# Expert slots in segments of 64, and expert products on 64-column groups

**Trace summary.** One profiled execution on the slowest core, in us unless ns is written; L12 is line 12 of the kernel. 1 busy time (PEld: TensorE's weight loads), 2 busy tenths in 40 slices (PEclk: granted clock), 3 DMA queues, 4 the chain that ended last, 5 costly groups with the idle time before them and its releaser, 6 DMA issues.

```text
span 587.8 us, 10628 instructions
## 1 busy us (share of the span) xinstructions
PE 517.1 (88%) x3814; PEld 453.0 (77%) x3814; DVE 245.2 (42%) x623; ACT 116.7 (20%) x242; POOL 215.5 (37%) x342
## 2 busy tenths in 40 slices
PE   6937998989998699999869989999887899999990
PEld 5525597989998699999726966666587799999980
DVE  5502323434417623332552146555257333333324
ACT  2201311212201022222002314433311122222210
POOL 4304006667722345553391000000021555556530
PEclk8787999999999989999979779999999999999995
DMA  8993008786433111110304419993030111111115
GB/s 230 206 216 110 1 7 256 195 202 198 101 89 105 29 33 41 42 43 27 98 0 126 127 44 257 264 231 84 1 108 2 35 41 42 41 41 42 36 33 167
DMA packets 48245, 58.09 MB, mean 99 GB/s; under 512 B 5180, under 2 KB 39902, under 8 KB 48193
## 3 DMA queue, kind: packets, MB, share of 16 engines
q1 hardware_dynamic: 41108, 44.54, 29.3%
q0 software_dynamic: 5856, 12.00, 7.4%
q10 hardware_dynamic: 1232, 0.89, 0.6%
HBM read 43.54 MB, written 13.86 MB: 98 GB/s over the span
## 4 chain that ended last, share of the span: by engine, by line
PE 66%; DMA 9%; DVE 9%; SPq 6%; issue 4%; POOL 4%; ACT 0%; POOLq 0%; DVEq 0%
PE bank L757 15%; PE bank L745 10%; PE bank L746 10%; DMA gather<-x_rows,fetch_row 5%; PE bank L901 5%; SPq L323 4%; PE bank L922 4%; PE bank L670 3%; PE bank L861 3%; PE bank L678 3%; PE bank L937 2%; PE bank L872 2%; PE bank L823 2%; POOL y_rows L491 1%; PE bank L801 1%
## 5 line engine op out<-in xcount | busy, mean ns | idle before, releaser
L599 ACT ACTIVATE hidt<-bank 128x384 f32<-128x384 f32 (+1 forms) x122 | 55.0, 451 | 248.5 <-PE bank L746 248.5
L745 PE MATMUL bank<-xt,arena 96*128 96x128 f32 x456 | 89.2, 277 | 1.0 <-DVE xt L1155 1.0
L746 PE MATMUL bank<-xt,arena 97*128 97x128 f32 x456 | 88.9, 276 | 0.0
L757 PE MATMUL bank<-w,hidt 128*128 x456 | 86.1, 326 | 0.0
L491 POOL DMA_INDIRECT y_rows<-gather,store_row x61 | 73.7, 1208 | 29.6 <-POOL store_row L489 25.4
L481 POOL DMA_INDIRECT gather<-x_rows,fetch_row x61 | 65.1, 1068 | 46.4 <-POOL fetch_row L478 40.3
L678 PE MATMUL bank<-ident 128*128 128x128 f32 x548 | 70.2, 287 | 5.6 <-POOL token_at L451 3.9
L745 PEld LDWEIGHTS bank<-xt,arena 96*128 96x128 f32 x456 | 71.7, 193 | 1.5 <-DVE xt L1155 1.5
L757 PEld LDWEIGHTS bank<-w,hidt 128*128 128x128 f32 x456 | 72.5, 190 | 0.0
L678 PEld LDWEIGHTS bank<-ident 128*128 128x128 f32 x548 | 66.9, 200 | 6.4 <-POOL token_at L451 3.9
L746 PEld LDWEIGHTS bank<-xt,arena 97*128 97x128 f32 x456 | 69.8, 193 | 0.0
(11 more groups left out here) (168 smaller groups left out, 684.4 us busy)
## 6 DMA issues: line engine op xcount, KB each, us to landing
w<-in_w_b SPq DMA_DIRECT2D x16, 576.0 KB
w<-in_w_d SPq DMA_DIRECT2D x16, 576.0 KB
arena<-in_fc SPq DMA_DIRECT2D x16, 384.0 KB
x_rows<-xn SPq DMA_DIRECT2D x20, 192.0 KB, 3.0
xn<-y_rows SPq DMA_DIRECT2D x12, 192.0 KB, 3.3
q_rows<-w SPq DMA_DIRECT2D x3, 768.0 KB, 4.3
arena<-q_rows SPq DMA_DIRECT2D x24, 96.0 KB, 4.2
gather<-y_rows SPq DMA_DIRECT2D x8, 192.0 KB, 3.9
```

Of the source, the lines that this page charges most:

```text
L599: act.activation(hidt[u][:, n * per:(n + 1) * per, :], h_ps[u][n][:, 0:per * P].rearrange("p (k t) -> p k t", t=P), ACT.Gelu).then_inc(s.h ...
L745: pe.matmul(o, s.tile_w[u][0:CH, 0, f], xt[u][0:CH, 0, :], start=True, stop=False)
L746: last = pe.matmul(o, s.tile_w[u][0:CH + 1, 1, f], xt[u][0:CH + 1, 1, :], start=False, stop=True)
L757: last = pe.matmul(y_banks[u][:, 0:C], hidt[u][:, k, :], s.w_out[:, ds(e, 1), k, :], start=(k == 0), stop=(k == s.chunks - 1))
```

**Old kernel.**

- median of 3 runs: 588.81 us (585.45 to 591.45)
- profiled execution: 589.68 us, span 587.8 us
- TensorE products busy: 517.1 us (88%)
- VectorE, GpSimd, ScalarE busy: 245.2, 215.5, 116.7 us
- mean granted TensorE clock: 0.948 of full speed
- second-layer products of A, first to last: 85.6 to 167.5 us
- second-layer products of B and D, first and last: 211.5 and 571.3 us
- window of D, 470 to 490 us: TensorE busy 20.00 us, VectorE 7.29, ScalarE 3.95, GpSimd 11.74
- chain that ended last: TensorE 66%, DMA 9%, VectorE 9%

**Reference program.**

```python
x = x + moe_A(norm(x))      # 8 experts, top 2, 192 -> 512 -> 192, plus a gated shared expert
x = x + moe_B(norm(x))      # 8 experts, top 1, 192 -> 768 -> 192
x = x + attention(norm(x))  # 12 heads of 16, positions added to the scores
x = x + moe_D(norm(x))      # 8 experts, top 2, 192 -> 768 -> 192
# one expert:
h = gelu(x @ W1[e] + b1[e])
y = h @ W2[e] + b2[e]
```

**Change tried.** Slots are handed out in segments of 64, and a tile holds two segments that may belong to two experts: 20 tiles in A, 12 in B, 20 in D. The contraction is split 128 and 65 instead of 96 and 97. Each first-layer product becomes four, by segment (64 moving columns) and by group of 64 stationary columns. Each second-layer product becomes two, one for each segment; the second segment's layer is first copied into a buffer by ScalarE. VectorE copies two first layers for a tile and adds two biases. The transposes become four products with the identity, on 64-column groups, one of which makes the row of ones. The weights come in three transfers for each expert instead of two.

```diff
+SEG = P // 2
+REST = C - P
+SEGS = TOKENS // SEG
 def slot_tiles(choices):
-    return (choices * TOKENS - E) // P + E
+    segments = (choices * TOKENS - E) // SEG + E
+    return (segments + 1) // 2
...
-                    sp.dma_start(s.w_in[CH:CH + 1, 1, :, :], a[up_bias].rearrange("(o e) f -> o e f", o=1)).then_inc(s.weights, 16)
+                    sp.dma_start(s.w_in[REST:REST + 1, 1, :, :], a[up_bias].rearrange("(o e) f -> o e f", o=1)).then_inc(s.weights, 16)
                     sp.dma_start(s.bias, a[down_bias].rearrange("(o e) d -> o e d", o=1).broadcast_to([P, E, C])).then_inc(s.weights, 16)
                 for e in some:
-                    sp.dma_start(s.w_in[0:CH, :, e, :], a[up][e].rearrange("(c p) f -> p c f", p=CH)).then_inc(s.weights, 16)
+                    sp.dma_start(s.w_in[:, 0, e, :], a[up][e][0:P, :]).then_inc(s.weights, 16)
+                    sp.dma_start(s.w_in[0:REST, 1, e, :], a[up][e][P:C, :]).then_inc(s.weights, 16)
                     sp.dma_start(s.w_out[:, e, :, :], a[down][e].rearrange("(k p) d -> p k d", p=P)).then_inc(s.weights, 16)
...
+            second_expert = act.alloc_register("act_second_expert")
+
+            def take_out(s, j):
+
+                act.reg_load(second_expert, expert_of[0:1, ds(2 * j + 1, 1)])
+                e = act.snap(second_expert, min_val=0, max_val=E - 1)
+                if j >= 2:
+                    act.wait_ge(s.y_ps, j - 1)
+                act.activation(s.tile_out[j % 2], s.w_out[:, ds(e, 1), :, :].rearrange("p o k c -> p (o k) c"),
+                               ACT.Copy).then_inc(tile_out_in, 1)
+
             def experts(s):
+                act.wait_ge(s.expert_of, 1)
+                act.wait_ge(s.weights, 16 * WEIGHT_LOADS)
+                act.wait_ge(s.in_rows, 16 * GROUPS * s.choices)
+                take_out(s, 0)
                 for j in range(s.tiles):
                     gelu_tile(s, j, j % 2)
+                    if j + 1 < s.tiles:
+                        take_out(s, j + 1)
...
-                transpose_rows(xs[j % DEPTH], x_ps[u]).then_inc(s.tile_xt_ps, 1)
+                src, dst = xs[j % DEPTH], tile_x_ps[u]
+                pe.matmul(dst[0:SEG, 0, :], src[:, 0:SEG], ident[:, :], start=True, stop=True)
+                pe.matmul(dst[SEG:P, 0, :], src[:, SEG:P], ident[:, :], start=True, stop=True)
+                pe.matmul(dst[SEG:P, 1, :], ones_col[:, :], ident[:, :], start=True, stop=True)
+                pe.matmul(dst[0:SEG, 1, :], src[:, P:C], ident[:, :], start=True, stop=True).then_inc(s.tile_xt_ps, 1)
             def load_expert(j, u):
-                pe.reg_load(expert_reg[u], expert_of[0:1, ds(j, 1)])
+                pe.reg_load(expert_reg[u], expert_of[0:1, ds(2 * j, 1)])
...
-                    f, o = slice((n * per + k) * P, (n * per + k + 1) * P), h_ps[u][n][:, k * P:(k + 1) * P]
-                    pe.matmul(o, s.tile_w[u][0:CH, 0, f], xt[u][0:CH, 0, :], start=True, stop=False)
-                    last = pe.matmul(o, s.tile_w[u][0:CH + 1, 1, f], xt[u][0:CH + 1, 1, :], start=False, stop=True)
+                    for half in range(2):
+                        own = slice(half * SEG, (half + 1) * SEG)
+                        for c, rows in ((0, P), (1, REST + 1)):
+                            for g in range(2):
+                                f = (n * per + k) * P + g * SEG
+                                last = pe.matmul(h_ps[u][n][g * SEG:(g + 1) * SEG, k * P + half * SEG:k * P + (half + 1) * SEG],
+                                                 s.tile_w[u][half][0:rows, c, f:f + SEG], xt[u][0:rows, c, own],
+                                                 start=(c == 0), stop=(c == 1))
                 last.then_inc(s.h_ps, 1)
...
+                if n == 0:
+                    pe.wait_ge(tile_out_in, tiles_before[s.name] + j + 1)
                 pe.wait_ge(s.hidt, 2 * j + n + 1)
                 per = s.chunks // 2
                 for k in range(n * per, (n + 1) * per):
-                    last = pe.matmul(y_banks[u][:, 0:C], hidt[u][:, k, :], s.w_out[:, ds(e, 1), k, :],
+                    pe.matmul(y_banks[u][0:SEG, 0:C], hidt[u][:, k, 0:SEG], s.w_out[:, ds(e, 1), k, :],
+                              start=(k == 0), stop=(k == s.chunks - 1))
+                    last = pe.matmul(y_banks[u][SEG:P, 0:C], hidt[u][:, k, SEG:P], s.tile_out[u][:, k, :],
                                      start=(k == 0), stop=(k == s.chunks - 1))
...
-                link(dve.tensor_tensor(over[:, :, :], count_ps.rearrange("p (e o) -> p e o", o=1).broadcast_to([P, E, NT]),
-                                       tile_at[:, 0:NT].rearrange("p (o t) -> p o t", o=1).broadcast_to([P, E, NT]), ALU.is_gt))
-                link(dve.tensor_reduce(n_tiles[:, :], over[:, :, :], AX.X, ALU.add))
+                link(dve.tensor_tensor(over[:, :, :], count_ps.rearrange("p (e o) -> p e o", o=1).broadcast_to([P, E, SEGS]),
+                                       seg_at[:, :].rearrange("p (o t) -> p o t", o=1).broadcast_to([P, E, SEGS]), ALU.is_gt))
+                link(dve.tensor_reduce(n_segs[:, :], over[:, :, :], AX.X, ALU.add))
...
             def take_layer(s, j, u, first):
-                dve.reg_load(tile_expert[u], expert_of[0:1, ds(j, 1)])
-                e = dve.snap(tile_expert[u], min_val=0, max_val=E - 1)
+                for half in range(2):
+                    dve.reg_load(tile_expert[u][half], expert_of[0:1, ds(2 * j + half, 1)])
                 if not first:
-                    dve.wait_ge(s.weights, 16 * (2 + 2 * E))
                     dve.wait_ge(s.h_ps, 2 * j - 2)
-                for c in range(2):
-                    rows = CH + c
-                    dve.tensor_copy(s.tile_w[u][0:rows, c, :], s.w_in[0:rows, c, ds(e, 1), :].rearrange("p o f -> p (o f)"))
+                for half in range(2):
+                    e = dve.snap(tile_expert[u][half], min_val=0, max_val=E - 1)
+                    for c, rows in ((0, P), (1, REST + 1)):
+                        dve.tensor_copy(s.tile_w[u][half][0:rows, c, :],
+                                        s.w_in[0:rows, c, ds(e, 1), :].rearrange("p o f -> p (o f)"))
             def take_channels(s, j, u):
                 dve.wait_ge(s.tile_xt_ps, j + 1)
-                dve.tensor_copy(xt[u][0:CH, :, :], x_ps[u]).then_inc(s.tile_xt, 1)
+                dve.tensor_copy(xt[u], tile_x_ps[u]).then_inc(s.tile_xt, 1)
             def first_layers(s):
                 dve.wait_ge(s.expert_of, 1)
-                dve.wait_ge(s.weights, 16 * (2 + 2 * E))
+                dve.wait_ge(s.weights, 16 * WEIGHT_LOADS)
                 for u in range(2):
                     take_layer(s, u, u, True)
             def experts(s):
                 def step(j, u, first, left):
-                    dve.reg_mov(y_expert[u], tile_expert[u])
+                    for half in range(2):
+                        dve.reg_mov(y_expert[half], tile_expert[u][half])
                     if left >= 2:
                         take_layer(s, j + 2, u, False)
                         take_channels(s, j + 2, u)
-                    e = dve.snap(y_expert[u], min_val=0, max_val=E - 1)
                     dve.wait_ge(s.y_ps, j + 1)
                     if j >= DEPTH:
                         dve.wait_ge(stored[j % DEPTH], moved(s, j - DEPTH))
-                    dve.tensor_tensor(y[j % DEPTH][:, :], y_banks[u][:, 0:C], s.bias[:, ds(e, 1), :].rearrange("p o c -> p (o c)"),
-                                      ALU.add).then_inc(s.y, 1)
+                    for half in range(2):
+                        rows = slice(half * SEG, (half + 1) * SEG)
+                        e = dve.snap(y_expert[half], min_val=0, max_val=E - 1)
+                        last = dve.tensor_tensor(y[j % DEPTH][rows, :], y_banks[u][rows, 0:C],
+                                                 s.bias[rows, ds(e, 1), :].rearrange("p o c -> p (o c)"), ALU.add)
+                    last.then_inc(s.y, 1)
```

More of the change, by code:

```diff
@@ L75, in build @@
         excl = sb("excl", [P, E, E])
-        tile_no = sb("tile_no", [P, TILES_A + 1])
+        tile_no = sb("tile_no", [P, 2 * TILES_A])
+        seg_at = sb("seg_at", [P, SEGS])
+        ones_col = sb("ones_col", [P, SEG])
         tile_at = sb("tile_at", [P, TILES_A])
@@ L99, in build @@
         weight = [sb(f"weight{k}", [P, NT]) for k in range(2)]
-        over = sb("over", [P, E, NT])
-        n_tiles = sb("n_tiles", [P, E])
+        over = sb("over", [P, E, SEGS])
+        n_segs = sb("n_segs", [P, E])
         cum = sb("cum", [P, E, E])
-        first_tile = sb("first_tile", [P, E])
-        end_tile = sb("end_tile", [P, E])
+        first_seg = sb("first_seg", [P, E])
+        end_seg = sb("end_seg", [P, E])
         place = sb("place", [P, NT, E])
@@ L114, in build @@
         back_row_of = sb("back_row_of", [P, TILES_A], i32)
-        expert_f = sb("expert_f", [P, TILES_A])
-        expert_of = sb("expert_of", [P, TILES_A], i32)
```

(79 more changed lines are left out.)

**Forecast.** TensorE was taken to bound the expert stages: tiles of 274 us before become 171 + 74 = 245, 29 us saved, less 3 us at stage starts. It predicted 564 us, between 545 and 625.

**After the run.** Faster: a run takes 4.6% less time than it did.

The changed kernel takes 561.31 us (median of 4 runs, 558.7 to 564.4) against 588.48 us for the kernel before (median of 4): a ratio of 0.954, 95% interval 0.9467 to 0.9614. So 27 us were saved; 564 us was predicted. The profiled execution spans 558.2 us against 587.8.

The account below looks back on a forecast made before the run.

Parts of the forecast that it names:

- Do short products on two column groups overlap?: First-layer products in the expert stages: overlapping, 30 ns a record; the opposing case, 56 ns each, 113 us more, about 675 us.
- What does a tile cost?: TensorE's time a tile: wide 5.1 us before, 5.35 after; stage A 3.5 before, 3.7 after; together 274 against 245 us.
- the 4 turning records before: Transposes of a stage B or D tile in the old kernel: 4 records at 0.112 us, two for each f32 product.
- Is the tile count what pays?: Expert stages: wide tiles cut from 38 to 32, stage A's from 23 to 20, 29 us saved in all.
- Stage A was forecast to save 7 us: Stage A, taken as bounded by TensorE: 23 tiles in 81 us before, 20 tiles in 74 us after.
- Starts of stages: Each expert stage's start: four more weight copies, mostly behind the first gather, costing 3 us in all.

**Why the prediction came out near, and which of its steps failed.**

The time was forecast within 3 us, but by luck: its steps erred in opposite directions. The main cause of the measured 27 us is twofold. The expert weights move faster in the new arrangement: the kernel before with the contraction split 128 and 65 and the three transfers that go with it, and nothing else, took 575.7 us instead of 587.4. And fewer tiles, with overlapping column groups, take it on to 561.3 us.

- **Do short products on two column groups overlap?** Forecast: yes, 30 ns a record. It held: 29 ns (48 records in 1.40 us). It is also what makes the change pay. With the first layer on all 128 stationary columns, half as many records took 0.118 us each, and the kernel 709.3 us. The Trainium skill, "TensorEngine Tiling (Array Packing)", section "Key Properties", says that tiles of the array load weights and multiply in parallel, and that a change of tiling mode drains the engine. The trace agrees with the first: 29 ns a record with a weight load ahead of each. It is in line with the second: from the last 64-column record to the first full-column one it is 0.21 us instead of 0.10, and the weight load there starts 0.01 us ahead of its product instead of 0.11.

- **What does a tile cost?** Forecast: 5.1 us before and 5.35 after for a wide tile, 3.5 and 3.7 in stage A, so 274 us against 245. The step that failed is the 4 turning records before: a transpose leaves one record, not two. The page of before says so, with 122 records for 61 tiles of two transposes (line, operands, count, busy us, mean ns, idle before):

```profile
L670 PE MATMUL bank<-ident,gather 128*96 128x128 f32 x122 | 24.0, 279 | 12.0 <-DMA gather<-x_rows,fetch_row 11.6
```

  So the forecast had 14 us too much before, and 7 too much after, where a wide tile's 5.35 were 5.19. The transposes took 0.22 us a tile and the identity products take 0.44, and the tiles were 4.85 and 3.3 us before, 5.19 and 3.60 after. By these, 38 x 4.85 + 23 x 3.3 = 260 us become 32 x 5.19 + 20 x 3.60 = 238: 22 us, not 29. The three stages saved 20.6 us.

- **Is the tile count what pays?** Forecast: yes, in all three stages. It held in B and D. With the changed kernel's products but the old 23, 15 and 23 tiles the kernel took 598.9 us, 23 us slower than the whole tiles of before with the same transfers (575.7 us): that is the price of the finer tiles. Nine tiles fewer then bring 37.6 us.

- **Stage A was forecast to save 7 us; it saved 2.6.** By the tiles just given, 76 us become 72, so only 4 were to be had. None of the 2.6 shows as the tile count's, since the whole tiles of before with the new transfers take 83.1 us there and the changed kernel 83.5. The forecast took A for bounded by TensorE. But stage B's weights come in beside it, and gathers are late: A took 10 us more than its tiles before and 11.5 after. TensorE waited 7.3 us for gathers in A before and 4.6 after, but the clock granted over the stage fell from 1.00 to 0.96. In the changed kernel the timeline of TensorE shows a steady first layer, then one wait and what follows it:

```profile
79.88 1.10 PE L788 MATMUL bank<-xt,tile_w 128*64 128x64 f32 x32
...
89.65 0.47 PE L764 MATMUL bank<-ident,gather 128*64 128x128 f32 x1 [2.81 <-DMA gather<-x_rows,fetch_row]
...
90.56 1.92 PE L788 MATMUL bank<-xt,tile_w 128*64 128x64 f32 x32
```

  and its windows (granted clock, DMA share and GB/s at the end of a line) show why 32 records then take 1.92 us instead of 1.10:

```profile
84.00:90.00 6.00, 3.19 (x72) 2.61 (x70) 3.11 (x9) 1.61 (x3) 4.20 (x7) 0.89 1.02 309
90.00:96.00 6.00, 6.00 (x88) 5.57 (x86) 2.11 (x6) 1.61 (x3) 1.58 (x3) 0.54 0.50 150
```

  TensorE was busy 3.19 of 6 us while the DMA engines were full; the granted clock then averaged 0.54, so near its lower level of 1.2 GHz. With stage B's weights moved behind A, the stage took 74 us and waited for no gather, and with the whole tiles of before, moved likewise, it took just under 80. Each of these is one execution. The changed kernel's products with the old 23 tiles ran A at a granted clock of 1.00 in their one trace, so the drop is not shown to come in every execution.

- **Not in the forecast at all: 11 us ahead of stage A.** The forecast did not price the new weight transfers. The row of zeros that GpSimd waits for stands behind these weights in one queue (SyncE's), and TensorE stood 12.96 us for it at the routing's table product (2.38 us after the change). The new transfers move 289 GB/s there instead of 202. The kernel before with the new split and its transfers, and nothing else, starts A at 72.5 instead of 81.75 us; with stage B's weights moved behind A as well, which leaves the program the same up to there, it starts A at 70.3, so these transfers can account for all 11 us. What differs between the two starts is in the main the wait for GpSimd and the clock behind it: after waits of 12.96 us (the kernel before) and 4.25 us (A at 72.5) TensorE's next 18 records took 4.19 and 3.79 us, after 2.62 us (A at 70.3) and 2.38 us (the changed kernel) 2.25; the granted clock over the 5 us behind the table product was 0.53 and 0.66 in the first two, and 1.00 in the others. Moving the store ahead of the weights was not tried. The Trainium skill, "DMA: Bandwidth & Descriptors", section "Rules for kernel authors", names 128 partitions and large transfers for the highest rate. The trace agrees on the partitions only in part: two transfers of 96 rows in place of one of 2 x 96, on the old 96 partitions, already moved 258 GB/s. On size it does not bear the rule out here, since the faster transfers are the smaller ones.

- **Starts of stages** were forecast to lose 3 us. TensorE's first wait for a turned tile grew from 0.51 to 1.50 us in stage B and to 1.6 in D, and stayed at 0.6 in A, so 2 us, which the stage times above contain; the stretches outside the stages lost 2.2 us more.

In sum: forecast 29 - 3 = 26 us (563 by that sum; 564 was given). Measured in the traces: 20.6 from the stages and 11.1 ahead of them, less 2.2 elsewhere. That the stages gave 8 us less than the forecast's 29 and the overlooked queue 11 more nearly cancelled, and this is why the number came close.

**What to carry to other kernels.**

A finer tiling paid here because two column groups ran at a time: each cost 29 ns a record, two records for what takes one full-column record of 0.118 us with as many moving columns. Count the records of each kind on the page before pricing them, since a transpose left one record here and an f32 product two. When a diff also rearranges transfers, look at what stands behind them in the same queue: here a store of 0.8 KB behind the weights kept TensorE waiting for 13 us.

**What the runs showed that was not expected.**

- The form of a weight transfer matters much at equal bytes and full DMA engines: 202 GB/s for one transfer of 2 x 96 rows, 258 for two of 96, 279 to 293 for one of 128 rows and one of 64 (six kernels), each with the second layer's transfer between. Why the single one is slow was not tried.
- A transposed f32 tile costs half an identity product: 0.11 us for a transpose of 128 columns, against 0.22 us for a pair of concurrent 64-column products (two records each).
- A gather that comes 2.8 us late costs more than the wait: the granted clock fell to 0.54 in the next 6 us, and that tile took 6.4 us from its first turning record to the next tile's (89.65 to 96.02) instead of 3.60.
